# A one-core vision-transformer layer in fp32: position matrix on 128 partitions, tokenizer by four products for three patches, values kept in a place of their own, last row of tiles finished tile by tile

## The chip, the core and the metric

The kernel runs on one core of a Trainium2 chip. A core has a matrix engine (TensorE, PE in the rows, with a weight-load side PEld), a vector engine (VectorE, DVE), a scalar engine (ScalarE, ACT), GpSimd (POOL) and SyncE (SP), which here only issues transfers. The metric is the time of the device for one execution, in microseconds. All data is float32. Each fp32 product of the program is two MATMUL instructions in the trace (one product row in the program's order is `x1`, and `x2` in the profile).

## What is computed

```python
# x: 64 images, 3 x 96 x 96
parts = [x] + [shift2d(x, +-8, +-8) for four diagonal shifts]   # 15 channels
patches = 16x16 patches of concat(parts)                        # 64 x 36 x 3840
h = layernorm(patches) * gamma + beta @ W.T + b                 # 64 x 36 x 192

q, k, v = heads(h @ Wq), heads(h @ Wk), heads(h @ Wv)           # 12 heads of 16
ids = clip(i - j) ; pos_k = (rel @ Wpk)[ids] ; pos_q = (rel @ Wpq)[ids]
scores = q.k + q.pos_k[i,j] + pos_q[i,j].k                      # 64 x 12 x 36 x 36
h = h + softmax(scores / sqrt(48)) @ v @ Wo                     # residual
# then: layernorm, router (lowest 15% of tokens attend, others mix), FFN, layernorm
```

## The kernel before

All engines run hand-written programs with semaphores; the order on each engine is the order of the code. Tokens are 18 tiles of 128 (36 tokens x 64 images), handled as six rows of three tiles (`GRID` = 6, `TPR` = 3).

**Tokenizer** (to 173 us). A patch of 16x16 with four shifted copies is the same as a window of 4 x 4 blocks of 8x8 pixels, of which neighbouring patches share half. `xs` holds the pixels, 12 block rows in seven column pairs, the two halves of a column pair on partitions 0-63 and 64-127. `tok_row(i)` runs, for each of three tiles and each of three or four block rows, six products (`tok_product`, L467: two column positions `s`, three channels) of 128 x 128 weights with 193 moving columns (192 outputs and a sum). Mean and variance of a patch come from the ones column and from sums of squares: ACT squares a block row (`squares`, L1263), DVE sums its channels (`channel_sum`, L887), POOL adds block rows (L1401 to L1409), DVE adds columns (`window_squares`, L895 to L899), PE sums partitions (`tok_squares`, L474), and DVE normalises (`tok_out`, L907 to L921). The gain is multiplied into the weights at the start (`gained`, L867, `centre_in`, L871, L872), and two sums over all weights, one with gamma and one with beta, are made by DVE reductions over 24 and 30 blocks (L929, L933) after POOL's product with beta (L1395).

**Attention, first part** (173 to 289 us). PE transposes the tokens (L509), makes the projected relative table (L534), then q and k for all tiles (L553, 24 units of two products). The position terms are two sets of products. `p2c` (L568): for each pair of key tokens, 128 partitions hold two tokens x 64 images, and 37 columns per head serve both; DVE and ACT each copy one token's half (64 partitions x 432) into `cmat`, which has 64 partitions (L984, L1286). `c2p` (L582): the same with queries; DVE adds each half onto `cmat` (L991, 36 adds), and each pair of rows is sent to a scratch in HBM (L378). Then the values of 18 tiles (L593) are biased by DVE (L998) into a ring of nine tiles inside `ann`; from tile 9 on each needs an earlier transfer to HBM to have left the ring. Sixteen idle products (`keep_clock`) and the zeroing of padding rows follow.

**Attention loop** (289 to 371 us): 32 pairs of images; DVE adds the position block to the scores (L1026), softmax is spread over DVE, POOL and ACT, PE transposes (L615) and multiplies by values (`blend`, L627). Position blocks and values come back from HBM in pairs (L394, L405).

**Rest** (371 us to the end): output projection, layernorm, router, mixing, sparse attention, FFN (L830, L840) and the last layernorm. In the last part DVE and POOL treat a row of three tiles at a time (`final`, `out_norm`, L1049 to L1059, L1435), and SP sends each tile (L448).

## Time and profile before

| | us |
|---|---|
| median of 3 runs | 604.37 (601.33 to 605.29) |
| profiled execution, its span | 604.8 |
| tokenizer, to the last transpose | 173.9 |
| q and k | 177.4 to 211.6 |
| position products and adds | 213.0 to 267.8 |
| values, zeroing, clock products | 267.8 to 289.0 |
| attention loop | 289.0 to 370 |
| rest | 370 to 604.8 |

PE is busy 88% of the span, DVE 60%, ACT 28%, POOL 30%. A busy time is not yet a bound: a stage's bound is the engine whose work follows without gaps in the chain of waits, and the chain of this execution runs on PE for 71% of the span and on DVE for 17%. The granted TensorE clock has two levels, 1.0 (2.4 GHz) and 0.5 (1.2 GHz); its mean over a stretch stands in the table of windows. Mean clock over the span is 0.906.

### The profile page before, as it was taken

The numbers are of one execution on the slowest core, as the hardware profiler recorded it, in microseconds if no ns is written. First come the engines' busy times: TensorE is split into PE (matmuls) and PEld (weight loads), VectorE is DVE, ScalarE is ACT, GpSimd is POOL, SyncE is SP. The second block draws the span as 40 slices with busy tenths as digits, with TensorE's granted clock in tenths as the row PEclk, the third lists the DMA queues.
The fourth block names the chain that finished last, engine by engine and source line by source line (L and its number), as shares of the span: only waits on it lengthen the run. The fifth ranks groups of instructions, "written<-read, shape, count | busy, mean of one in ns | idle before, by whom it ended". The sixth has DMA issues, their size and how long they took to land.

```text
span 604.8 us, 9854 instructions
## 1 busy us (share of the span) xinstructions
PE 531.1 (88%) x4070; PEld 449.5 (74%) x4070; DVE 363.3 (60%) x715; ACT 171.9 (28%) x298; POOL 182.2 (30%) x192
## 2 busy tenths in 40 slices
PE   1949899999989999969999997879979869999991
PEld 1939899999954499858877776766769755777771
DVE  3799753140157455873799994751657848676322
ACT  0501012010011245000277773554413104333320
POOL 1162220220070000000599893341440045333300
PEclk9979899999979955788999999977999957999997
DMA  8992000000000000578244446234400030000000
GB/s 235 252 237 59 1 2 1 0 8 1 1 1 0 1 0 1 116 164 253 50 74 77 80 74 179 68 110 110 83 1 4 2 114 0 26 30 22 21 22 20
DMA packets 56536, 37.75 MB, mean 62 GB/s; under 512 B 30588, under 2 KB 54028, under 8 KB 56396
## 3 DMA queue, kind: packets, MB, share of 16 engines
q1 hardware_dynamic: 52476, 32.95, 23.3%
q10 hardware_dynamic: 3760, 3.69, 2.2%
q8 instruction: 32, 0.52, 0.4%
q0 software_dynamic: 256, 0.49, 0.3%
q14 instruction: 12, 0.10, 0.1%
HBM read 24.05 MB, written 13.07 MB: 61 GB/s over the span
## 4 chain that ended last, share of the span: by engine, by line
PE 71%; DVE 17%; DMA 4%; issue 4%; ACT 1%; POOL 1%; SPq 0%; POOLq 0%; DVEq 0%; ACTq 0%
PE bank L467 16%; PE bank L830 7%; PE bank L553 6%; PE bank L604 5%; PE bank L840 5%; PE bank L568 5%; PE bank L459 5%; DVE arena_x L991 3%; PE bank L703 3%; PE bank L627 2%; PE bank L615 2%; DMA arena_qk<-in_wtok 2%; PE bank L674 2%; DVE arena_qk L895 2%; DVE red L933 2%
## 5 line engine op out<-in xcount | busy, mean ns | idle before, releaser
L467 PE MATMUL bank<-arena_qk,arena_x 128*128 128x193 f32 x792 | 136.5, 335 | 12.9 <-DMA arena_x<-in_x 12.9
L467 PEld LDWEIGHTS bank<-arena_qk,arena_x 128*128 128x128 f32 x792 | 135.1, 196 | 12.9 <-issue 12.9
L1424 POOL TENSOR_TENSOR arena_nn<-arena_nn,st 100x432 f32<-100x432 f32 x32 | 36.5, 1140 | 116.4 <-DVE st L1031 116.2
L830 PE MATMUL bank<-arena_ht,arena_qk 96*128 96x384 f32 x144 | 50.2, 508 | 1.3 <-ACT arena_ht L1326 1.3
L830 PEld LDWEIGHTS bank<-arena_ht,arena_qk 96*128 96x128 f32 x144 | 28.5, 199 | 20.6 <-issue 2.4
L1313 ACT ACTIVATE arena_nn<-arena_nn 100x432 f32<-100x432 f32 x32 | 18.3, 572 | 69.7 <-POOL arena_nn L1424 69.7
L840 PE MATMUL bank<-arena_qk,arena_x 128*128 128x192 f32 x216 | 37.0, 328 | 0.7 <-ACT arena_x L1374 0.7
L840 PEld LDWEIGHTS bank<-arena_qk,arena_x 128*128 128x128 f32 x216 | 35.0, 189 | 2.9 <-ACT arena_x L1374 2.6
L1275 ACT COPY arena_ht<-bank 96x256 f32<-96x256 f32 x18 | 6.1, 369 | 107.9 <-PE bank L509 107.9
L1374 ACT ACTIVATE arena_x<-bank,bf1s 128x384 f32<-128x384 f32 x36 | 20.9, 580 | 55.7 <-PE bank L830 55.7
L907 DVE TENSOR_SCALAR st<-bank 128x3 f32<-128x3 f32 x6 | 1.0, 159 | 58.8 <-PE bank L474 58.7
L553 PE MATMUL bank<-arena_ht,wat 96*96 96x384 f32 x96 | 34.2, 522 | 1.0 <-DVE arena_ring L955 1.0
L604 PE MATMUL bank<-arena_qk 32*36 32x72 f32 x768 | 34.0, 403 | 0.0
L459 PE MATMUL bank<-cs 128*128 128x128 f32 x174 | 30.7, 298 | 1.2 <-ACT arena_ring L1297 0.6
L1430 POOL TENSOR_TENSOR arena_nn<-arena_nn,rs 100x432 f32<-100x432 f32 x32 | 30.9, 964 | 1.6 <-DVE rs L1015 1.1
L568 PEld LDWEIGHTS bank<-bdt,arena_qk 96*128 96x128 f32 x144 | 29.7, 323 | 2.0 <-issue 2.0
L568 PE MATMUL bank<-bdt,arena_qk 96*128 96x111 f32 x144 | 30.0, 412 | 1.4 <-issue 1.4
L459 PEld LDWEIGHTS bank<-cs 128*128 128x128 f32 x174 | 22.7, 190 | 10.8 <-issue 7.1
L1435 POOL TENSOR_TENSOR lnb<-lnb,nhalf 128x3 f32<-128x3 f32 x12 | 10.3, 860 | 66.4 <-DVE lnb L1236 47.4
L553 PEld LDWEIGHTS bank<-arena_ht,wat 96*96 96x96 f32 x96 | 16.8, 176 | 17.9 <-issue 14.7
L1013 DVE TENSOR_REDUCE rs<-arena_nn 100x12 f32<-100x432 f32 x32 | 29.2, 913 | 1.3 <-ACT arena_nn L1313 1.3
L1381 POOL TENSOR_TENSOR rst<-st,nhalf 128x3 f32<-128x3 f32 x6 | 5.2, 860 | 80.4 <-DVE st L912 80.4
(174 smaller groups left out, 966.5 us busy)
## 6 DMA issues: line engine op xcount, KB each, us to landing
arena_x<-in_x SPq DMA_DIRECT2D x8, 576.0 KB, 19.6
c_scratch<-arena_x SPq DMA_DIRECT2D x18, 216.0 KB, 2.6
arena_nn<-c_scratch SPq DMA_DIRECT2D x32, 121.5 KB
arena_qk<-in_wtok SPq DMA_DIRECT2D x5, 576.0 KB, 12.6
chosen_scratch<-arena_nn SPq DMA_DIRECT2D x2, 864.0 KB, 6.5
v_scratch<-arena_nn ACTq DMA_DIRECT2D x6, 288.0 KB, 3.9
arena_ring<-v_scratch SPq DMA_DIRECT2D x48, 36.0 KB
normed_scratch<-arena_nn SPq DMA_DIRECT2D x6, 288.0 KB, 2.8
```

What stands on the lines that cost most here:

```text
L459: pe.matmul(bank[:, b, 0:P], ident, ident, start=True, stop=True)
L467: pe.matmul(bank[:, n % (2 * TPR), 0:D + 1], xs[:, r, c, q0:q0 + 2, :], wg[:, a, s, c, :], start=(first and k == 0), stop=(last and k == 2 ...
L553: mm = pe.matmul(bank[0:HALF, u % 6, 0:CHUNK], wat[:, which, kk, m * HALF:(m + 1) * HALF], ht[:, kk, i * CHUNK:(i + 1) * CHUNK], start=(kk ...
L568: mm = pe.matmul(dst[:, :, m, e, :], ke[:, m, e, 2 * jp:2 * jp + 2, :].rearrange("p t b -> p (t b)"), bdt[:, 1, m, e:6:2, T - 2 - 2 * jp:T ...
L604: mm = pe.matmul(bank[64 * ib:64 * ib + T, GQ * (n % 2) + g, m * 2 * T:(m + 1) * 2 * T], qt[32 * g:32 * g + 32, m, :, 2 * n + ib], ke[32 * ...
L830: mm = pe.matmul(bank[:, 4 + u % 2, 0:CHUNK], wf[:, kk, W1 + k * P:W1 + (k + 1) * P], nt_[:, kk, i * CHUNK:(i + 1) * CHUNK], start=(kk == ...
L840: mm = pe.matmul(bank[:, 6 + n % 2, 0:D], hid[:, i % 3, k, j * P:(j + 1) * P], w2s[:, k, :], start=(k == 0), stop=(k == FF // P - 1))
L1013: dve.tensor_reduce(rs[0:100, n % NR, :], v3(sring[0:100, n % NR, :]), AX.X, ALU.add).then_inc(s_tot, 1)
L1313: act.activation(sring[0:100, n % NR, :], sring[0:100, n % NR, :], ACT.Exp, scale=float((3 * DH) ** -0.5)).then_inc(s_exp, 1)
L1374: act.activation(hid[:, i % 3, k, :], bank[:, 4 + u % 2, 0:CHUNK], ACT.Gelu, bias=bf1s[:, k:k + 1]).then_inc(f1_ready, 1)
L1424: pool.tensor_tensor(sv, sv, mx[0:100, n % NR, :].unsqueeze(2).to_broadcast([100, H, T]), ALU.subtract).then_inc(s_sub, 1)
L1430: pool.tensor_tensor(sv, sv, rs[0:100, k % NR, :].unsqueeze(2).to_broadcast([100, H, T]), ALU.mult).then_inc(s_nrm, 1)
```

## The change

Four edits, made together.

1. **Tokenizer by four products for three patches.** `xs` gets four column sets per block row instead of seven positions: for patches A, B, C of a row of three tiles, two sets serve A and C, two serve the middle. Four products of 128 columns (`u` = 2, 3, 0, 1), each over three channels, replace three tiles x two positions. For that DVE forms differences and sums of pixels in place (`columns`, three operations a block row) and of weights (`paired`, two operations of 579 elements for each of four weight groups); ACT halves one product and DVE combines the four (`tok_out` starts with four more operations on 193 elements). The sums over weights go to PE: `weight_sums`, 30 products with two weight columns (gamma, beta), and no beta product on POOL and no reductions on DVE. The input `x` is padded and has 18432 elements a partition instead of 13824, loaded as one whole piece per chunk (7 transfers, not 14). The relative table's projection (L534) moves between rows 2 and 3 of the tokenizer, its DVE work behind row 2.
2. **Position matrix on 128 partitions.** Heads are split: product m = 0 (six heads) goes to output partitions 0-63, m = 1 to 64-127, one token at a time, 216 columns each. `cmat` is 128 x 36 x 216. One copy takes a bank of 432 columns on 128 partitions; ACT takes even, DVE odd pairs. One add of 128 x 432 does a pair of rows. The scratch write goes in pieces of 216 elements (864 B) per row and image half.
3. **Values in their own place** inside `ax`, 18 tiles, no wait for transfers; three tiles' values are made between p2c and c2p. k is evicted by ACT once (`kt1`), and the masked copies `ke` are made by DVE from it. The first three q/k units run ahead of the last row's transposes. Zeroing of `arg` and `ann` goes from DVE to POOL; the sixteen clock products ahead of the loop are gone; zeros are sent to the scratch before the position rows, not behind them. `wat` and `wos` are loaded into the end of `ax` once rows 0 and 1 of tiles are made.
4. **Last row tile by tile.** The last three tiles get add, moments, power and scaling one by one (`last_sum`, `last_norm`), and the last tile is sent in two halves, by SP and by ACT.

Tokens are numbered so that a tile holds tokens t and t + 3; the blend reads its columns in that order.

```diff
-            def tok_product(n, a, r, first, last):
-                for s in range(2):
-                    for c in range(CH):
-                        pe.matmul(bank[:, n % (2 * TPR), 0:D + 1], xs[:, r, c, q0:q0 + 2, :], wg[:, a, s, c, :], ...)
+            def tok_product(i, u, a, r, first, last):
+                b, c0 = tok_acc(i, u)
+                for c in range(CH):
+                    mm = pe.matmul(bank[:, b, c0:c0 + D + 1], xs[:, slot(r), c, u, :], vw[:, a, u, c, :], ...)
+            def weight_sums(k):
+                pe.wait_ge(s_w[k], 16)
+                for c in range(6):
+                    mm = pe.matmul(bank[0:2, 7, 0:D], gbs[:, 6 * k + c, :], wraw[k][:, c, :], ...)
...
+            def columns(r):
+                dve.wait_ge(sq_ready, o + 1)
+                dve.tensor_tensor(row[:, :, 0, :], row[:, :, 0, :], row[:, :, 1, :], ALU.subtract)
+                dve.tensor_tensor(u2, u2, u3, ALU.subtract)
+                dve.scalar_tensor_tensor(u3, u3, 2.0, u2, ALU.mult, ALU.add)
...
-                for m in range(2):
-                    for e in range(2):
-                        mm = pe.matmul(dst[:, :, m, e, :], ke[:, m, e, 2 * jp:2 * jp + 2, :],
-                                       bdt[:, 1, m, e:6:2, T - 2 - 2 * jp:T - 2 - 2 * jp + WIN], ...)
+            def positions(src, side, t, b, c0):
+                for m in range(2):
+                    mm = pe.matmul(bank[64 * m:64 * m + 64, b, c0:c0 + HALF_C],
+                                   src[:, m, t, :], bdt[:, side, m, :, T - 1 - t:2 * T - 1 - t], ...)
...
-                for par in range(2):
-                    dst = cmat[:, 2 * ip + par, :, :]
-                    dve.tensor_tensor(dst, win(ip + T // 2, par, 0), dst, ALU.add).then_inc(c_ready, 1)
+                dst = cmat[:, 2 * ip:2 * ip + 2, :, :]
+                dve.tensor_tensor(dst, bank[:, (ip + T // 2) % 4, 0:2 * HALF_C], dst, ALU.add).then_inc(c_ready, 1)
...
-                if n >= 9 and n % TPR == 0:
-                    dve.wait_ge(vz_out[n // TPR % 3], 16)
-            keep_clock(16, 6)
```

PE's order from the last tokenizer row to the loop, before (names: `bank` is PSUM, `bdt` the relative tables, `arena_ht` the transposed tokens, `arena_qk` q and k):

```order
L467 MATMUL bank<-arena_qk,arena_x 128x193 x54
L474 MATMUL bank<-ones,arena_nn 128x1 x3
L509 MATMUL bank<-cs,nat 96x128 x12
L534 MATMUL bank<-arena_ring,wat 96x71 x8
L553 MATMUL bank<-arena_ht,wat 96x384 x48
L568 MATMUL bank<-bdt,arena_qk 128x3x37 x72
L582 MATMUL bank<-bdt,arena_qk 128x3x74 x36
L593 MATMUL bank<-wat,arena_ht 128x192 x36
L459 MATMUL bank<-cs 128x128 x16
```

The same place now:

```order
L508 MATMUL bank<-arena_qk,arena_x 128x193 x36
L516 MATMUL bank<-ones,arena_qk 128x1 x3
L558 MATMUL bank<-cs,nat 96x128 x6
L586 MATMUL bank<-arena_ht,arena_x 96x384 x6
L558 MATMUL bank<-cs,nat 96x128 x6
L586 MATMUL bank<-arena_ht,arena_x 96x384 x42
L626 MATMUL bank<-bdt,arena_x 64x216 x72
L616 MATMUL bank<-arena_x,arena_ht 128x192 x6
L626 MATMUL bank<-bdt,arena_qk 64x216 x72
L616 MATMUL bank<-arena_x,arena_ht 128x192 x30
```

The last tokenizer row has 36 products instead of 54 (a middle row 48 instead of 72). The position products are 144 of 216 columns and 64 weight columns, where 72 of 111 and 36 of 222 with 128 weight columns stood.

DVE between two `tok_out`, before (a row in the middle of the tokenizer):

```order
L887 TENSOR_REDUCE arena_nn<-arena_ring 128x448 x2
L895 SCALAR_TENSOR_TENSOR arena_qk<-arena_qk,cs 128x448
L896 SCALAR_TENSOR_TENSOR arena_qk<-arena_qk,cs 128x448
L899 TENSOR_TENSOR arena_nn<-arena_qk 128x384
L907 TENSOR_SCALAR st<-bank 128x3
```

And now:

```order
L943 TENSOR_TENSOR arena_x<-arena_x 128x3x256
L946 TENSOR_TENSOR arena_x<-arena_x 128x3x128
L948 SCALAR_TENSOR_TENSOR arena_x<-arena_x 128x3x128
L953 TENSOR_REDUCE arena_nn<-arena_ring 128x512
L943 TENSOR_TENSOR arena_x<-arena_x 128x3x256
L946 TENSOR_TENSOR arena_x<-arena_x 128x3x128
L948 SCALAR_TENSOR_TENSOR arena_x<-arena_x 128x3x128
L953 TENSOR_REDUCE arena_nn<-arena_ring 128x512
L962 SCALAR_TENSOR_TENSOR arena_qk<-arena_qk,cs 128x512
L963 SCALAR_TENSOR_TENSOR arena_qk<-arena_qk,cs 128x512
L967 TENSOR_TENSOR arena_qk<-arena_qk 128x256
L968 TENSOR_TENSOR arena_qk<-arena_qk 128x128
```

Six `columns` operations have come in for two block rows, and every operation has grown from 448 to 512 elements.

## Rows read from the trace of the kernel before

**Rows 1.** Chain of waits, whole span: start us, length us, engine and line

```profile
41.34 8.25 DVE red L929
...
52.78 10.01 DVE red L933
...
75.07 23.62 PE bank L467 x144
...
100.46 23.62 PE bank L467 x144
...
177.44 34.15 PE bank L553 x96
...
212.99 29.98 PE bank L568 x144
...
267.19 0.62 DVE arena_x L991
...
271.35 7.80 DMA v_scratch<-arena_nn
279.66 5.03 PE bank L593 x28
```

**Rows 2.** Timeline, DVE and PE at the start: start, us, [idle before]

```profile
10.63 1.36 DVE L867 TENSOR_TENSOR arena_qk<-arena_qk,gams 128x1152 f32<-128x1152 f32 x1 [7.08 <-DMA arena_qk<-in_wtok]
12.94 19.53 PE L467 MATMUL bank<-arena_qk,arena_x 128*128 128x193 f32 x108 [12.94 <-DMA arena_x<-in_x]
```

**Rows 3.** Groups of instructions by line and shape, DVE: busy us, mean ns

```profile
L867 DVE TENSOR_TENSOR arena_qk<-arena_qk,gams 128x1152 f32<-128x1152 f32 x5 | 6.8, 1353 | 9.3 <-DMA arena_qk<-in_wtok 9.3
L896 DVE SCALAR_TENSOR_TENSOR arena_qk<-arena_qk,cs 128x448 f32<-128x448 f32 x6 | 4.1, 677 | 0.0
L899 DVE TENSOR_TENSOR arena_nn<-arena_qk 128x384 f32<-128x384 f32 x6 | 3.3, 558 | 0.2
L915 DVE SCALAR_TENSOR_TENSOR nat<-swb,st,bank 128x192 f32<-128x192 f32 x18 | 6.3, 408 | 0.0
L961 DVE TENSOR_TENSOR bdt<-arena_ring,cs 96x426 f32<-96x426 f32 x4 | 3.8, 1008 | 0.0
```

**Rows 4.** Timeline of DVE around one `window_squares` and `tok_out`

```profile
67.72 3.28 DVE L887 TENSOR_REDUCE arena_nn<-arena_ring 128x448 f32<-128x1344 f32 x2
...
74.54 0.69 DVE L895 SCALAR_TENSOR_TENSOR arena_qk<-arena_qk,cs 128x448 f32<-128x448 f32 x1 [3.53 <-POOL arena_qk L1406]
...
76.33 0.15 DVE L907 TENSOR_SCALAR st<-bank 128x3 f32<-128x3 f32 x1
...
78.92 3.28 DVE L887 TENSOR_REDUCE arena_nn<-arena_ring 128x448 f32<-128x1344 f32 x2
```

**Rows 5.** Windows: stretch, length, busy us of PE, PEld, DVE, ACT, POOL, PEclk, DMA

```profile
213.00:243.00 30.00, 30.00 (x145) 30.00 (x146) 15.39 (x17) 15.31 (x17) 0.00 (x0) 0.52 0.00 1
243.00:268.00 25.00, 20.04 (x80) 16.01 (x79) 22.69 (x37) 0.92 (x1) 0.00 (x0) 0.89 0.66 146
285.00:371.00 86.00, 84.00 (x1543) 67.43 (x1544) 73.46 (x131) 54.14 (x96) 66.66 (x64) 1.00 0.43 81
```

**Rows 6.** Groups by line and shape: position adds, blend, sparse-attention logits

```profile
L991 DVE TENSOR_TENSOR arena_x<-bank,arena_x 64x432 f32<-64x432 f32 x36 | 21.8, 605 | 2.1 <-PE bank L582 0.9
L627 PE MATMUL bank<-arena_ring 128*48 128x36 f32 x512 | 17.8, 215 | 0.6 <-ACT arena_ht L1301 0.6
L762 PE MATMUL bank<-arena_qk 96*32 96x36 f32 x256 | 8.0, 322 | 2.0 <-DVE arena_qk L1153 2.0
```

**Rows 7.** Timeline of PE, one blend of the attention loop

```profile
309.62 0.56 PE L627 MATMUL bank<-arena_ring 128*48 128x36 f32 x16
```

**Rows 8.** Page, GB/s in 40 slices of 15.1 us

```profile
GB/s 235 252 237 59 1 2 1 0 8 1 1 1 0 1 0 1 116 164 253 50 74 77 80 74 179 68 110 110 83 1 4 2 114 0 26 30 22 21 22 20
```

**Rows 9.** Timeline, first add of the loop, and DVE at the end of the kernel

```profile
290.12 0.76 DVE L1026 TENSOR_TENSOR arena_nn<-bank,arena_nn 100x432 f32<-100x432 f32 x1 [0.72 <-DVE arena_nn L1004]
...
592.73 0.36 DVE L1233 TENSOR_TENSOR nat<-bank,nat 128x192 f32<-128x192 f32 x1 [1.60 <-PE bank L840]
```

More of the change, by code:

```diff
@@ L589, in _, with values @@
-            for n in range(NT):
+            for u in range(3, 4 * GRID):
+                qk_unit(u)
+            def values(n):
                 if n >= 2:
@@ L595, in _, with p2c_taken @@
                 mm.then_inc(v_ps, 1)
+            def p2c_taken(jp):
+                pe.wait_ge(p2c_dve if jp % 2 else p2c_act, jp // 2 + 1)
+            def positions(src, side, t, b, c0):
+                for m in range(2):
+                    mm = pe.matmul(bank[64 * m:64 * m + 64, b, c0:c0 + HALF_C].rearrange("p (h w) -> p h w", w=T),
+                                   src[:, m, t, :], bdt[:, side, m, :, T - 1 - t:2 * T - 1 - t], start=True, stop=True)
+                return mm
+            pe.wait_ge(bd_ready, 4)
+            for jp in range(T // 2):
+                pe.wait_ge(kt_ready, 2 * max((2 * jp + 1) // GRID + 1, GRID - 1))
+                if 2 <= jp < 4:
+                    pe.wait_ge(q_ready, 2 * GRID - 3 + jp)
+                if jp >= 4:
+                    p2c_taken(jp - 4)
+                for jj in range(2):
+                    mm = positions(kt1, 1, 2 * jp + jj, jp % 4, jj * HALF_C)
+                mm.then_inc(p2c_ps, 1)
+            for n in range(TPR):
+                values(n)
+            pe.wait_ge(q_ready, 2 * GRID)
+            for ip in range(T // 2):
+                u = ip + T // 2
+                if ip < 4:
+                    p2c_taken(u - 4)
+                else:
+                    pe.wait_ge(c_ready, ip - 3)
+                for ii in range(2):
+                    mm = positions(qt, 0, 2 * ip + ii, u % 4, ii * HALF_C)
+                mm.then_inc(c2p_ps, 1)
+            for n in range(TPR, NT):
+                values(n)
             def scores(n):
@@ new lines, in values_out @@
+            def values_out(n):
+                dve.wait_ge(v_ps, n + 1)
+                dve.tensor_tensor(vn[:, n, :], bank[:, 6 + n % 2, 0:D], brow_bc("bv1"), ALU.add).then_inc(vz_ready, 1)
+            for jp in range(1, T // 2, 2):
+                dve.wait_ge(p2c_ps, jp + 1)
+                dve.tensor_copy(cmat[:, :, :, 2 * jp:2 * jp + 2].rearrange("p i h j -> p j h i"),
+                                bank[:, jp % 4, 0:2 * HALF_C].rearrange("p (j h i) -> p j h i", j=2, i=T)).then_inc(p2c_dve, 1)
@@ L993, in _ @@
+            dve.wait_ge(c_ready, T // 2)
             dve.memset(bank[:, 0:2 * GQ, 0:4 * T], 0.0).then_inc(sbank_zero, 1)
[L994 to L998 removed]
+            for n in range(TPR, NT):
+                values_out(n)
             dve.wait_ge(vz_ready, NT)
@@ L1241, in out_norm, with last_sum, last_norm @@
                     centre(2, nat[:, n, :], nat[:, n, :], n).then_inc(y_out, 1)
-            for i in range(GRID + 2):
+            def last_sum(n):
+                dve.wait_ge(f2_ps, n + 1)
+                dve.wait_ge(res_ready, n + 1)
+                dve.tensor_tensor(nat[:, n, :], bank[:, 6 + n % 2, 0:D], nat[:, n, :], ALU.add).then_inc(y_ready, 1)
+                dve.wait_ge(y_ready, n + 1)
+                moments(2, GRID - 1, nat, (n % TPR,))
+                dve.tensor_scalar(lnb[:, 2, n, 2:3], lnb[:, 2, n, 1:2], EPS, None, ALU.add).then_inc(ln3_var, 1)
+            def last_norm(n):
+                dve.wait_ge(ln3_rstd, GRID + n % TPR)
+                centre(2, nat[:, n, :], nat[:, n, :], n).then_inc(y_out, 1)
+            for i in range(GRID + 1):
                 if i < GRID:
@@ L1249, in _ @@
                     out_norm(i - 2)
+            for n in range(NT - TPR, NT):
+                last_sum(n)
+                last_norm(n)
         @block.scalar
@@ L1271, in _ @@
                         squares(r)
+                if i < GRID:
+                    mid_out(i)
+                if i == 0:
+                    act.wait_ge(swc_ps, 5)
+                    act.copy(swc[:, :], bank[0:2, 7, 0:D]).then_inc(swc_ready, 1)
+                if i == GRID:
+                    for u in range(3):
+                        qk_out(u)
                 if i:
@@ L1486, in _ @@
                         residual(n)
+            for n in range(NT - TPR, NT):
+                pool.wait_ge(ln3_var, GRID + n % TPR)
+                pool.tensor_tensor(lnb[:, 2, n, 2:3], lnb[:, 2, n, 2:3], nhalf[:, 0:1], ALU.pow).then_inc(ln3_rstd, 1)
 def kernel(**a):
```

547 lines of the change are left out of this document (297 added, 250 removed).

## Prediction, made blind

> **What bounds the kernel now.** The page says PE 88% busy, but busy time is not the bound in every stage, so I read the chain of waits first, then the windows of each stage, then the groups of instructions for prices, and the timeline where one engine waits for another.
>
> The tokenizer: from 75.07 us a middle row of tiles takes 23.62 us of products, 144 instructions of 164 ns, and the next starts 1.77 us later (squares and transposes): 25.39 us a row, on PE [rows 1]. DVE has slack there. Ahead of that stand two DVE reductions over weights, 8.25 and 10.01 us [rows 1]. So the start is DVE's, the rows are PE's.
>
> q and k: 34.15 us of PE [rows 1], 96 instructions; half of this is at the low clock for the first 6 us, at full clock 31.0 (322 ns each, as 384 columns at the rate above give 326).
>
> Position terms: 213.0 to 267.8 us [rows 1]. The first half (p2c) is 29.98 us for 144 instructions, 208 ns each for only 111 moving columns, at a granted clock of 0.52, with PEld busy for all 30 us [rows 5]: loads of 128 weight columns at 1.2 GHz set the pace, not the copies (DVE and ACT 15 of 30 us). The second half (c2p) is DVE's: 36 adds of 605 ns [rows 6], 22.7 busy us of 25 [rows 5].
>
> Then 22.3 us pass between the last add (267.8) and the first add of the loop (290.1) [rows 1, 9]: 7.80 us of them are a value transfer leaving the ring, the rest values, clock products and zeroing. From there to the end are 604.8 - 290.1 = 314.7 us, in which the change touches only the last row of tiles.
>
> **The change part by part**, as a time line of the new kernel against the profiled 604.8 us (0.07% over the median of the runs, 604.37; I make no correction).
>
> *Prices on DVE.* Two-input operations: 558 ns for 384 elements, 1353 for 1152 [rows 3], so 1.035 ns an element: 768 elements 0.96 us, 579 0.76, 256 0.43, 128 0.29. The form with a scalar: 677 ns for 448 and 408 for 192 [rows 3], so 0.61 for 384, 0.74 for 512. The channel sum is 1.64 us for 1344 inputs [rows 4], 1.88 for 1536. `columns` is then 0.96 + 0.56 + 0.61 + 0.1 for two waits = 2.2 us a block row.
>
> *Start.* DVE's list up to the first normalised row: five gains 6.8, four centre additions 3.0 (576 elements each), eight `paired` 6.1, five `columns` 11.0, five channel sums 9.4, two `window_squares` of 2.1 each: 40.5 us. It begins at 10.6, with the first weights [rows 2]. The first pixels landed at 12.9 [rows 2]; the first piece of x is now a third larger, so about 15.8, plus ACT's table load and square to 18.6: some 5 us of waiting. POOL's chain of three additions made DVE wait 3.53 us [rows 4], 4.0 at 512 elements. Bias copy 0.7, `tok_out` 4.3 (below). Sum: 10.6 + 40.5 + 5 + 4 + 0.7 + 4.3 = 65. PE's row 2 needs two more `columns` and a sum, 6.3 us: 71.5; on PE itself row 1 starts when block row 4 is in columns (52.8) and with a few us at low clock ends at 72.5, plus 1.2 of transposes. So row 2 starts at 73.7 instead of 75.07: what the reductions give (18 us) is eaten by `columns`, `paired` and the larger input. The input itself, 13.4 MB by my count of shapes at the 235 to 252 GB/s of the first slices [rows 8], is complete at about 57 us, ahead of each use by this list. Bounds: nothing waits but the pixels, 68; each waits once more for POOL, 80.
>
> *Rows.* A middle row has 96 instructions: 15.75 + 1.77 = 17.5 us on PE. DVE now has two `columns` 4.4, two sums 3.8, the wait for POOL 4.0, window squares 2.1, `tok_out` 2.7 (76.33 to 78.92 and a wait [rows 4]) plus four operations on 193 elements 1.6: 18.6 us. DVE becomes the bound of these rows by 1 us. The four blocks of the relative table add 5.2 us of DVE behind row 2 (four of 1.008 [rows 3] and four small), of which PE's lead hides about a us. Row 3 starts at 91.2, row 4 at 115, row 5 at 132.3; it has 72 instructions, 11.8 + 0.6, and ends at 144.7. Transposes 2.4 and 24 q/k units 31.0 follow; the three units ahead of the last transposes cover the 3 us of the last `tok_out`. End of q and k: 178.1, before 211.6. Gain 33.5 (with 73.7 above).
>
> *Positions.* Each side has 144 instructions of 216 columns, at 164 ns per 193 columns 184 ns: one after another 26.4 us a side. That is more than the adds now take (18 of 0.6 = 11) and than the copies (18 of 0.9, as 15.39 us for 17 [rows 5], on two engines = 8), so PE sets the end. The question is whether the two halves of output partitions run at once. For: the blend (L627) alternates products to partitions 0 and 64. Its 16 instructions take 0.56 us from the first start to the last end [rows 7], one lasts 215 ns [rows 6], so they start (0.56 - 0.215)/15 = 23 ns apart. One after another 36 columns need 31 ns at the rate above, and a load of 48 weight columns 39 (208 ns for 128, halved for full clock). Both must overlap with the neighbour's. Against: L762, with four blocks of 32 partitions, 256 instructions in 8.0 us, 31 ns each [rows 6], just the serial rate; its operands are strided, the blend's are not, and the positions' are not. I take the nearer geometry, 64 partitions and whole rows: halves overlap, 13.2 us a side. The price of the other end is 26.4.
>
> The Trainium skill, TensorEngine Tiling (Array Packing), section Tiling Modes, says that with at most 64 weight columns the array works as two tiles that load and multiply independently. By that page the stage is 13.2 us a side, by L762's row 26.4; L627's row is on the page's side.
>
> The clock: at 0.52 p2c stayed for 30 us with its weight loads as the limit [rows 5]; the loop's small products hold 1.00 [rows 5]. The new loads are 64 columns under 216 moving ones, so products follow each other without gaps, and I take full clock. Three tiles of values between, 2.0. So c2p starts at 193.3 and its last add is at 207.1.
>
> *To the loop.* On PE and DVE: bank zeroing 0.8, 15 tiles of 0.72 (7 in 5.03 [rows 1]) 10.8, one score product and its wait 1.2: 219.9. But the position block must go to HBM and back first: 4.0 MB, with 1.8 MB of values beside it. Slices of this stage moved up to 253 GB/s [rows 8], but in pieces of 3456 B; now 864 B. Bounds: 240 GB/s, 24 us; 150 GB/s, 38 us. I take 26, near the upper rate since the input's 1536 B pieces had 235 to 252 [rows 8]. First block back and added: 193.3 + 1.5 + 26 + 3 = 223.8. The transfer is now late by 4 us, where before it hid behind DVE's adds. Zeros for the scratch, 1.8 MB, are out of the way earlier.
>
> *Loop and rest* as before. DVE adds from a block in another order of the same 432 elements. *Tail:* behind the last product (add at 592.73 [rows 9]) one tile's statistics and scaling replace three's, 1.3 us, and the last transfer is half a tile with nothing queued ahead: 2.5 us in all (1 to 4). 314.7 - 2.5 = 312.2.
>
> Sum: 223.8 + 312.2 = **536**.
>
> **The rivals.**
> *Halves do not overlap.* c2p starts at 206.5 and ends at 232.9; the transfer keeps up (4.0 MB in 26 us); the loop's first add comes at 232.9 + 0.6 + 0.8 + 10.8 + 1.2 = 246.3: 558.5. L762 speaks for it. Chance 0.25.
> *Transfers or DVE give back more.* C at 150 GB/s puts the first block at 235.8: 548. Or the DVE list waits for POOL in each row as well as working, 22 us a row: 550. The second has the row of 3.53 us behind it, already counted once. Together 0.15.
> *Low clock with overlap.* 26.4 a side at 1.2 GHz: first add near 246.5, 559. For it: p2c now. 0.06.
> *Slower.* The position products run at the clock of today's p2c and one after another: 288 x 368 ns = 106 us where 56 stood. First add at 178.1 + 106 + 2 + 0.6 + 0.8 + 10.8 + 1.2 = 299.5: 611.7. It decides from 360 ns an instruction on; the products are twice as many columns as before, which only saves DVE and ACT work. Against it: nothing in the new loads is longer than the streaming. 0.04.
>
> **How the numbers follow.** Forecast 0.50, with its own range 526 to 546 (start 68 to 80 partly absorbed, transfer 24 to 31). The range 521 to 562 takes in the rival of serial halves, the transfer, the rows and the low clock with overlap, and leaves out some 0.15 to both sides. About 1% is what a measurement can tell from no change: over 1% faster 0.95, within 0.01, slower 0.04.
>
> **What would show it.** Right: row starts of products 18 to 19 us apart with PE idle about 1 us a row and DVE in the chain; q and k end near 178; position products in pairs, 72 in some 13 us, PEclk 1.0; the first loop add released by a transfer of c_scratch. Wrong: position instructions 184 ns apart (serial); a clock of 0.5 in that stage; row starts over 20 us apart; PE idle ahead of row 1 beyond 53 us.

## The result, and the profile after

The changed kernel takes 517.8 us (median of 6 runs, 517.1 to 519.9) against 604.2 for the kernel before on the same chip: a ratio of 0.8574, 95% interval 0.8552 to 0.8596. The forecast was 536.0 with a range of 521 to 562. The direction and the largest step held, but the gain is 86 us and not 68, and the time lies below the range. The profiled execution spans 515.9 us (device time 517.75, some 1.8 us of it outside the span); I compare spans, 604.8 and 515.9.

On the page of the changed kernel PE is busy 90% of the span, DVE 67%. Its 40 slices of 12.9 us, clock and rate (before: [rows 8]):

```profile
PEclk9996999999999999999999999799989669999999
...
GB/s 334 432 273 0 2 71 1 1 0 3 1 138 0 1 112 265 147 62 79 84 85 69 192 41 138 114 132 28 0 3 2 45 90 1 48 23 19 17 19 39
```

The input comes at up to 432 GB/s, where the slices before had 235 to 252 [rows 8], and the clock is nearly full in all but five of the slices. The chain of waits (start, length, what), to be held against [rows 1]:

```profile
47.10 7.16 PE bank L508 x24
55.10 12.00 PE bank L508 x72
68.87 15.73 PE bank L508 x96
86.92 1.55 PE bank L570 x16
88.47 15.78 PE bank L508 x96
106.02 15.73 PE bank L508 x96
123.52 11.80 PE bank L508 x72
137.08 3.89 PE bank L586 x12
142.36 27.09 PE bank L586 x84
169.46 13.32 PE bank L626 x144
185.19 13.32 PE bank L626 x144
200.48 9.14 PE bank L616 x52
```

L508 are the tokenizer's products, L586 q and k, L626 the positions, L616 the values. DVE's two weight reductions are gone from the chain; rows 2 to 5 start 19.6 us apart (with the relative table's product L570 between), then 17.55 and 17.5, where there were 25.39 [rows 1]; a side of positions takes 13.32 us at full clock, where p2c took 29.98. The timeline of DVE and PE where the loop begins (before: [rows 9]):

```profile
211.59 0.66 DVE L1117 TENSOR_TENSOR arena_nn<-bank,arena_nn 100x432 f32<-100x432 f32 x1 [1.31 <-PE bank L663]
...
210.38 1.06 PE L663 MATMUL bank<-arena_qk 32*36 32x72 f32 x24 [0.78 <-DVE arena_x L1075]
```

The first addition is released by PE's scores, not by a transfer. And DVE's work on the last tile:

```profile
511.10 0.35 DVE L1337 TENSOR_TENSOR nat<-bank,nat 128x192 f32<-128x192 f32 x1
...
512.90 0.38 DVE L1150 TENSOR_SCALAR nat<-nat,lnb 128x192 f32<-128x192 f32 x1 [0.66 <-POOL lnb L1609]
```

From the last product's sum to the end it is 515.9 - 511.10 = 4.8 us, before 604.8 - 592.73 = 12.1 [rows 9].

By stage, forecast and measured: row 2 of tiles starts at 73.7 and 68.87 (-4.8); from there to the end of q and k 104.4 and 100.6 (-3.8); from there to the start of c2p 15.2 and 15.7 (+0.5); from there to the first addition of the loop 30.5 and 26.4 (-4.1); from there to the end 312.2 and 304.3 (-7.9). Together -20.1, which is 536.0 - 515.9. The experiments go through these one by one.

### The profile page after: what moved, and what is told of

It reads as the page before. It is cut to its first block, busy times and chain, and to the rows that moved or that the text cites. A ratio compares the mean times of both kernels' runs of the same rounds, so it can differ in the third digit from the quotient of the medians.

```text
span 515.9 us, 9593 instructions
## 1 busy us (share of the span) xinstructions
PE 463.3 (90%) x3906; PEld 373.0 (72%) x3906; DVE 346.3 (67%) x759; ACT 171.8 (33%) x308; POOL 179.3 (35%) x194
## 4 chain that ended last, share of the span: by engine, by line
PE 78%; DVE 14%; DMA 3%; ACT 2%; issue 2%; POOL 1%; POOLq 0%; SPq 0%; DVEq 0%
PE bank L508 15%; PE bank L890 9%; PE bank L900 6%; PE bank L586 6%; PE bank L663 6%; PE bank L626 5%; PE bank L494 4%; PE bank L763 3%; PE bank L686 3%; PE bank L674 2%; PE bank L616 2%; PE bank L845 2%; PE bank L714 2%; PE bank L734 2%; DMA arena_ht<-in_wtok 2%
## 5 line engine op out<-in xcount | busy, mean ns | idle before, releaser
L508 PE MATMUL bank<-arena_qk,arena_x 128*128 128x193 f32 x528 | 93.5, 339 | 3.0 <-DVE arena_x L948 3.0
L508 PEld LDWEIGHTS bank<-arena_qk,arena_x 128*128 128x128 f32 x528 | 91.3, 199 | 4.6 <-issue 4.6
L900 PEld LDWEIGHTS bank<-arena_qk,arena_x 128*128 128x128 f32 x216 | 35.0, 189 | 2.9 <-ACT arena_x L1499 2.6
L1519 POOL TENSOR_TENSOR arena_qk<-arena_nn 128x512 f32<-128x512 f32 x6 | 8.3, 1389 | 79.3 <-DVE arena_nn L953 79.3
L586 PE MATMUL bank<-arena_ht,arena_x 96*96 96x384 f32 x96 | 31.3, 487 | 0.0
L1368 ACT ACTIVATE arena_ring<-arena_x 128x1536 f32<-128x1536 f32 x12 | 17.6, 1484 | 36.0 <-DVE arena_nn L953 29.9
L494 PE MATMUL bank<-cs 128*128 128x128 f32 x142 | 26.9, 304 | 0.7 <-ACT arena_ring L1422 0.5
L586 PEld LDWEIGHTS bank<-arena_ht,arena_x 96*96 96x96 f32 x96 | 15.6, 164 | 14.6 <-issue 14.6
L663 PEld LDWEIGHTS bank<-arena_qk 32*36 32x36 f32 x768 | 23.2, 207 | 2.8 <-DVE arena_x L1075 1.0
L1070 DVE TENSOR_SCALAR arena_qk<-arena_x,cs 96x384 f32<-96x384 f32 x24 | 11.9, 543 | 19.6 <-ACT arena_x L1381 15.2
L1122 DVE TENSOR_REDUCE st<-arena_nn 100x12 f32<-100x432 f32 x32 | 23.5, 734 | 1.1
```

The lines of the kernel that those rows point to most:

```text
L494: pe.matmul(bank[:, b, 0:P], ident, ident, start=True, stop=True)
L508: mm = pe.matmul(bank[:, b, c0:c0 + D + 1], xs[:, slot(r), c, u, :], vw[:, a, u, c, :], start=(first and c == 0), stop=(last and c == CH - 1))
L586: mm = pe.matmul(bank[0:HALF, u % 6, 0:CHUNK], wat[:, which, kk, m * HALF:(m + 1) * HALF], ht[:, kk, i * CHUNK:(i + 1) * CHUNK], start=(kk ...
L663: mm = pe.matmul(bank[64 * ib:64 * ib + T, GQ * (n % 2) + g, m * 2 * T:(m + 1) * 2 * T], qt[32 * g:32 * g + 32, m, :, 2 * n + ib], ke[32 * ...
L900: mm = pe.matmul(bank[:, 6 + n % 2, 0:D], hid[:, i % 3, k, j * P:(j + 1) * P], w2s[:, k, :], start=(k == 0), stop=(k == FF // P - 1))
L1122: dve.tensor_reduce(mx[0:100, n % NR, :], v3(sring[0:100, n % NR, :]), AX.X, ALU.max).then_inc(s_max, 1)
```

## Experiments

Each is the changed kernel with one edit, unless said otherwise. "First addition" is DVE's first of the attention loop (211.59 in the changed kernel), "last sum" that of the last tile (511.10).

**The start: is it how x is loaded?** Two edits, one halving the partitions of a transfer, one shortening its contiguous pieces from 12 KB to 2 KB:

```diff
-            eng.dma_start(xs[:, NB - r1:NB - r0, :, :, :], x[:, NB - r1:NB - r0, :, :, :])
+            for h in range(2):                                  # e1_x_halves
+                eng.dma_start(xs[64 * h:64 * h + 64, NB - r1:NB - r0, :, :, :], x[64 * h:64 * h + 64, ...])
+            for c in range(CH):                                 # e2_x_2kb
+                eng.dma_start(xs[:, NB - r1:NB - r0, c, :, :], x[:, NB - r1:NB - r0, c, :, :])
```

> The changed kernel with each piece of the input x sent as two transfers of 64 partitions (as before the change), pieces still 12 KB long a partition. Theory A (the input came at 432 GB/s because its pieces are long): the rate of the second slice stays over 400 GB/s, the first pixels are there before 9 us, row 2 of tiles starts at 68.9, time as the changed kernel, 518. Theory B (it came fast because a transfer covers 128 partitions): the rate falls to 235 to 250 GB/s as in the kernel before, row 2 starts at 72 to 74, time 521 to 523.

> The changed kernel with each piece of the input x sent as three transfers, one a channel, so that the contiguous runs are 2 KB (1.5 KB before the change, 6 or 12 KB in the changed kernel); all 128 partitions in each. Theory A (length of the runs makes the rate): second slice 250 to 330 GB/s, first pixels 1 to 4 us later, row 2 starts 1 to 4 us later, time 519 to 522. Theory B (128 partitions make the rate): rate over 400, time 518. A third, that the start does not depend on the input at all in this range since DVE's list sets it: lower rate, but row 2 within 0.5 us of 68.9.

e1: 521.9 us, ratio 0.8656 [0.8614, 0.8698]. e2: 524.5, 0.868 [0.8641, 0.872]. Windows of the first 30 us (stretch, length, busy PE, PEld, DVE, ACT, POOL, clock, DMA share, GB/s), first the changed kernel, then e1, then e2:

```profile
0.00:15.00 15.00, 4.10 (x13) 1.52 (x13) 5.23 (x10) 4.25 (x3) 0.32 (x6) 1.00 0.89 347
15.00:30.00 15.00, 15.00 (x78) 12.13 (x79) 14.73 (x16) 2.97 (x2) 0.00 (x0) 1.00 1.03 433
```

```profile
0.00:15.00 15.00, 2.66 (x9) 1.13 (x10) 2.83 (x6) 2.77 (x2) 0.32 (x6) 1.00 0.88 204
15.00:30.00 15.00, 13.97 (x68) 10.66 (x66) 14.20 (x16) 2.97 (x2) 0.00 (x0) 1.00 1.04 281
```

```profile
0.00:15.00 15.00, 4.00 (x12) 1.41 (x12) 3.00 (x6) 2.37 (x2) 0.32 (x6) 1.00 0.88 338
15.00:30.00 15.00, 12.28 (x59) 10.05 (x60) 14.33 (x15) 4.42 (x4) 0.00 (x0) 1.00 1.05 388
```

The DMA engines are equally busy (0.88 and 1.04) and move two thirds as much when the pixels come in transfers of 64 partitions: 281 GB/s against 433, a rate between those of theory A and theory B. The number of transfers does not explain it: e2 has three times as many, with all partitions, and keeps 388, a tenth less. In the changed kernel DVE begins its gains at 9.87 us, and nothing holds it up after that until row 1 starts. Where it waits instead, in e1 and then in e2:

```profile
12.34 1.36 DVE L928 TENSOR_TENSOR arena_qk<-arena_ht,gbs 128x1152 f32<-128x1152 f32 x1 [11.20 <-DMA arena_ht<-in_wtok]
```

```profile
15.43 0.96 DVE L944 TENSOR_TENSOR arena_x<-arena_x 128x768 f32<-128x768 f32 x1 [5.96 <-ACT arena_ring L1369]
```

In e1 DVE waits for no pixel: its first weights land 2.5 us later, and it waits 0.6 us for the next ones. In e2 it waits for ACT's first square, and so for the first pixels (the square starts at 13.91 us, and at 7.62 in the changed kernel). Row 1 of tiles starts at 50.23 in e1 and 49.93 in e2, against 47.10; row 2 at 71.70 and 70.33, against 68.87. The start is better read at row 1: in the runs that leave it alone row 1 starts at 46.96 to 47.40 and row 2 at 67.35 to 68.87, since the first 24 instructions of row 1 take 5.67 to 7.16 us. Row 1 was forecast at 52.8, so 3.1 of the 5.7 us that I missed there hang on transfers of 128 partitions. But e2 costs 2.8 us at nearly the full rate: what counts is when the first pieces land, not the mean rate.

**Is what remains of the start DVE's?** DVE works without a gap from 9.87 to 47 us. This edit gives four of its five gain multiplications (1.35 us each) to ACT, as 24 products with a scale per partition:

```diff
-            gained(1)            # also 4, 2, 0: DVE
+            def gained_act(k):   # ACT, between its squares
+                act.wait_ge(s_w[k], 16)
+                for c in range(6):
+                    dst = vwk[:, k, c, 0:D] if k < 4 else wgc[:, c // CH, c % CH, :]
+                    act.mul(dst, wraw[k][:, c, :], gbs[:, 6 * k + c, 0:1]).then_inc(ga_ready, 1)
```

> The changed kernel with four of the five gain multiplications of the start (1.35 us each on DVE, 5.4 us) made on ACT, which is idle for 4 to 9 us between its squares there, as 24 products of 192 elements with a scale per partition (about 0.3 us each). In the changed kernel's trace DVE works without a gap from 9.87 to 47.1, when PE starts row 1. Theory A (DVE's own work sets the start, and the input is in time): row 1 starts 4 to 5.5 us earlier, the first addition of the loop is at 206.5 to 208 and the span at 511 to 512, ratio to the kernel before about 0.847. Theory B (the input sets it, as my prediction had it at 240 GB/s; at the measured 430 it would be over by 32 us): DVE shows waits for the pixels of 3 to 5 us, and row 1 starts within 1.5 us of 47.1. It computes the same result, and would be faster than both kernels by theory A.

512.96 us (5 runs), ratio 0.8483 [0.8437, 0.8528]; the interval does not touch that of the changed kernel. Its chain, up to row 2 of tiles:

```profile
42.18 5.84 PE bank L509 x24
48.86 12.00 PE bank L509 x72
62.63 15.73 PE bank L509 x96
```

Row 1 starts 4.9 us earlier, as theory A has it. Row 2 (62.63) and the first addition (205.35) come 6.2 earlier; the other 1.3 us are the first 24 instructions again (5.84 us, not 7.16). DVE waits for nothing but the first weights until 43 us (its next wait is for POOL), so behind these weights the input at 430 GB/s is off the path. The span is only 1.4 shorter (514.5), as the rest behind the first addition took 4.8 us more in this execution, the scatter treated below; the medians, 512.96 against 517.8, differ by 4.8. Against e13, which ran beside it on the same chip with the first addition at 211.26, it is 7.2 us. This is the fastest version here.

**How near is DVE to the bound of the rows?** Three useless additions of 384 elements a row (1.74 us), at three places of DVE's row: ahead of the output work (e8), behind the tiles' centring (e9), right ahead of the wait for POOL's sums (e13).

```diff
+            def probe(k):
+                for _ in range(k):
+                    dve.tensor_tensor(prb[:, :], prb[:, :], prb[:, :], ALU.add)   # each waits for the one before
...
+                        probe(3)                      # e13
                         window_squares(i + 1)
+                probe(3)                              # e8
                 tok_out(i)
+                probe(3)                              # e9, inside tok_out
                 dve.wait_ge(trstd, i + 1)
```

> The changed kernel with three useless additions of 384 elements on DVE (0.56 us each, each waiting for the one before, 1.8 us in all) ahead of the tokenizer's output work in each of the six block rows. It measures how near DVE is to the bound of these rows: the changed kernel has row starts 17.5 us apart with PE gap-free. Theory A (DVE's row is 17.6 us too, with the wait for POOL in it, so it has no slack): rows become 19.4 us apart once the lead (about 5 us) is used up, so PE waits about 4 rows x 1.8 - 5 = 2 to 4 us in the rows, and the last row's end is 1.8 later: span +3 to +6 us, 519 to 522. Theory B (DVE has slack of over 2 us a row): row starts stay 17.5 us apart and only the last tok_out is later, +0 to +2 us. Theory C (no slack and no lead): +10.8 us, 527.

> The changed kernel with the same three useless additions on DVE (1.8 us in each of the six block rows) as in the run before, now placed where DVE waits 3.95 us for POOL's square root. Ahead of the output work they made PE wait 4.1 us ahead of row 4 and the first addition of the loop came 4.4 us later (215.97 against 211.59). Theory A (the wait for POOL is idle time that can be filled, so DVE's own work is 13.6 us of a 17.6 us row): PE never waits, the first addition of the loop stays at 211.6 and the span at 516. Theory B (the wait is no true slack, since something else in DVE's row shifts with it): first addition at 214 to 216, as in the run before.

> The changed kernel with the three useless additions (1.74 us of DVE a row) now right ahead of DVE's wait for POOL's sums of squares, which is idle for 3.96 us in each row. In the run before they lay behind the tiles' variances, where DVE had waited only 0.1 us, so that run did not fill the wait it was meant for: DVE's row grew from 17.60 to 19.08 us, PE waited 3.38 us and the first addition of the loop came at 215.47. Theory A (the 3.96 us are slack, DVE's row is 13.6 us of work and a chain of three operations on POOL): the wait shrinks to 2.3 us, rows stay 17.5 to 17.6 us apart, the first addition of the loop stays at 211.6 (within 0.7). Theory B (DVE and POOL share something, so POOL's operations beside DVE's grow): the wait stays above 3 us, first addition at 213 to 216.

e8: 524.9 us, ratio 0.8685 [0.865, 0.8719]; its chain shows a wait of PE ahead of row 4 (put down as issue, and of the length by which DVE's rows fell behind), and the first addition comes at 215.97 (+4.4, though row 2 had started 1.5 us earlier in this execution):

```profile
104.58 4.12 issue
108.70 17.43 PE bank L510 x96
```

e9: 523.3, 0.8674 [0.8625, 0.8722], first addition 215.47. I had misplaced it: that wait of DVE is covered by the centring and only 0.1 us long. e13: 520.1, 0.8596 [0.8544, 0.8648], rows start without a wait and the first addition is at 211.26. DVE at that place, first of the changed kernel, then of e13:

```profile
71.44 0.75 DVE L962 SCALAR_TENSOR_TENSOR arena_qk<-arena_qk,cs 128x512 f32<-128x512 f32 x1 [3.97 <-POOL arena_qk L1524]
...
89.04 0.75 DVE L962 SCALAR_TENSOR_TENSOR arena_qk<-arena_qk,cs 128x512 f32<-128x512 f32 x1 [3.95 <-POOL arena_qk L1524]
```

```profile
67.08 3.64 DVE L1010 TENSOR_TENSOR probe<-probe 128x384 f32<-128x384 f32 x3
71.89 0.75 DVE L964 SCALAR_TENSOR_TENSOR arena_qk<-arena_qk,cs 128x512 f32<-128x512 f32 x1 [1.17 <-POOL arena_qk L1536]
...
90.26 0.75 DVE L964 SCALAR_TENSOR_TENSOR arena_qk<-arena_qk,cs 128x512 f32<-128x512 f32 x1 [1.17 <-POOL arena_qk L1536]
```

DVE's row is 89.04 - 71.44 = 17.60 us, PE's 17.5: they are level. At the two places outside the wait the 1.74 us lengthen the row in full or nearly so (19.28 and 19.08) and PE waits when its lead is gone. In the wait they are free in time, but only because PE's lead over DVE takes up what is left: three additions that take 1.74 us alone take 3.64 beside POOL's, and DVE's row is 18.37 us, 0.8 longer. By time e13 is theory A, by mechanism theory B has a part.

**Positions: where does the overlap come from?** e6 writes both products of a token to partitions 0 to 63, e5 issues four to one half and then four to the other (and waits for the copies of two banks at a time):

```diff
-                    mm = pe.matmul(bank[64 * m:64 * m + 64, b, c0:c0 + HALF_C] ...
+                    mm = pe.matmul(bank[0:64, b, c0:c0 + HALF_C] ...             # e6_one_half
...
-                for jj in range(2):                                              # e5_half_order
-                    mm = positions(kt1, 1, 2 * jp + jj, jp % 4, jj * HALF_C)
+            for m in range(2):
+                for k in range(4):                                               # tokens 2 jp to 2 jp + 3
+                    mm = pe.matmul(bank[64 * m:64 * m + 64, ...], src[:, m, t, :], bdt[:, side, m, ...])
```

> The changed kernel, with the position products of four tokens issued as four to output partitions 0 to 63 and then four to 64 to 127, instead of alternating token by token. In the changed kernel 72 products of a side (two recorded instructions each) took 13.32 us, 185 ns a product, and one after another they would take 368 ns each (26.5 us a side). Theory A (products start in program order and one can start as soon as its half of the output partitions is free): of eight products, three of a half run alone, the fourth beside the first of the other half, so eight take six slots of 368 ns and a side takes 19.9 us. Both stages together +13.2 us, span 529. Theory B (the two halves have queues of their own, so order doesn't matter): 13.3 us a side and span 516. Theory C (overlap comes only for pairs that read the same token): none, 26.5 us a side, span 542.

> The changed kernel, with both products of a token written to output partitions 0 to 63, in the old alternating order. The products of the second half of the heads overwrite those of the first, so the scores that follow are wrong, with the same amount of work everywhere else; the upper partitions of four banks are zeroed at the start. This measures the overlap by itself. If the two halves of output partitions are what lets two products run at once, each product takes 368 ns, a side 26.5 us, both stages +26.4 us together, span about 542. If products of 64 weight columns are simply twice as fast as my serial price, a side stays at 13.3 us and the span at 516. My forecast's rival that the halves do not overlap priced it at +22.5 us.

e6: 547.4 us, ratio 0.9043 [0.9016, 0.907]. e5: 526.3, 0.8705 [0.8673, 0.8737]. Chains, e6 and then e5:

```profile
169.34 26.45 PE bank L627 x144
195.78 2.41 PE bank L617 x12
198.19 26.45 PE bank L627 x144
```

```profile
169.37 17.71 PE bank L635 x144
187.08 2.40 PE bank L616 x12
189.49 15.09 PE bank L635 x144
```

The same products with the same 64 weight columns take 26.45 us a side in one half and 13.32 in two. All of the 26.2 us is on the path: the first addition is at 237.74. In groups of four it is 17.71 and 15.09, with PE waiting for nothing within either, between theory A (19.9) and B (13.3): overlap depends on the order of the program. Perhaps a product can start beside the other half's when more than one stands ahead of it; no run shows that, nor why the two sides differ.

**The matrix's way through DRAM.** Each write issued a second time, to another tensor, in pieces of 864 bytes (e10) or of 3456 (e11):

```diff
+                    sp.dma_start(cdb[:, i:i + 4, m * HALF_C:(m + 1) * HALF_C], <the same source>)   # e10, [B, T, HT_COLS]
+                    sp.dma_start(cdb[m, :, i:i + 4, :], <the same source>)                          # e11, [2, B, T, HALF_C]
```

> The changed kernel with each write of the position matrix to DRAM issued a second time, into another DRAM tensor, in the same pieces of 864 bytes; the reads of the loop wait for both. It asks how far from the path the transfer of the matrix is, which my prediction had on the path (26 us for 3.98 MB in such pieces, 153 GB/s). From the changed kernel's trace: writes from 187.49 on, reads issued at 206.87, first addition of the loop at 211.59, released by PE. Theory A (153 GB/s is the rate of such pieces): 7.96 MB take 52 us, first addition at about 243. Theory B (about 250 GB/s, what the stage showed at its busiest, is the limit): 9.7 MB with the values, 39 us, first addition at about 228, span 532. Theory C (some 430 GB/s as for the pixels, so there was much room): 22.6 us, first addition at 214 to 216, span 519.

> As the run before (the position matrix written twice), with the second copy laid out in DRAM so that each partition writes one piece of 3456 bytes instead of four of 864. The sources are the same. Theory A (short pieces are what costs): the second copy adds half of what it added in the run before or less, so the first addition of the loop lies nearer to 211.6. Theory B (bytes per transfer and its 64 partitions set the rate, not the length of the pieces): the same time of the first addition as in the run before, within 1.5 us.

e10: 536.9 us, ratio 0.8897 [0.8843, 0.895]. e11: 533.3, 0.8837 [0.8788, 0.8885]. Timeline of e10 at the first addition, and windows of e10 and e11:

```profile
229.79 0.61 DVE L1121 TENSOR_TENSOR arena_nn<-bank,arena_nn 100x432 f32<-100x432 f32 x1 [19.85 <-DMA arena_nn<-c_scratch]
...
187.00:225.00 38.00, 28.07 (x250) 23.19 (x246) 15.93 (x34) 0.00 (x0) 0.00 (x0) 0.88 0.91 244
```

```profile
187.00:225.00 38.00, 27.68 (x248) 22.84 (x244) 15.78 (x33) 0.00 (x0) 0.00 (x0) 0.88 0.92 249
```

228.85 in e11 against 229.79: the length of the pieces is worth at most a microsecond for 4 MB, and both stages run at some 245 GB/s, as theory B had it. SyncE's queue in the changed kernel, its writes and its first reads:

```profile
187.49 14.84 SPq L415 DMA_DIRECT2D c_scratch<-arena_x  x18
206.87 1.62 SPq L425 DMA_DIRECT2D arena_nn<-c_scratch  x4
```

From the first issue of a write to the first of a read it is 19.4 us, and from 187 to 207 us the whole core moves 239 GB/s. A first read takes 3.2 us until its addition starts (226.58 to 229.79 in e10), so by this estimate the block is there at 210.1, 1.5 us ahead of PE's scores: the transfer is just covered.

**The fillers ahead of the loop**, which the change dropped:

```diff
             pe.wait_ge(vz_ready, NT)
+            keep_clock(16, 6)
             pe.wait_ge(sbank_zero, 2)
```

> The changed kernel with the 16 filling products ahead of the loop restored (96 recorded instructions of 128 columns on PE, which only keep it busy). The change removed them. In the kernel before they lay between the values and the first scores. The changed kernel's full clock holds from 53.21 to 329.69 without them. Theory A (PE is the path to the loop now, and the fillers keep up no clock that is not up anyway): the first addition of the loop comes later by their length, 2.0 to 3.9 us (16 products of 128 columns recorded in 1.98 us elsewhere), and nothing is given back: span 518 to 520. Theory B (the transfers of the position matrix decide when the loop starts, with PE waiting for them): no change, 516. Theory C (they pay for themselves by a better clock later): below 516.

522.2 us, ratio 0.865 [0.8602, 0.8698]. Its chain, from the last values on:

```profile
199.19 9.13 PE bank L616 x52
208.75 3.84 PE bank L494 x32
```

The fillers take 3.84 us on PE, and the first addition comes at 213.73, at full clock both times. That is only 2.1 us later than without them, but this execution was 1.3 us ahead when the last values began (199.19 against 200.48). From there to the first addition it is 14.5 us instead of 11.1: the fillers cost 3.4, near the upper end of theory A, and nothing is given back.

**The end.** e3 sends the last tile whole, e4 finishes the last row's three tiles together as before (with the last tile in halves), and e7 is the kernel *before* with this part of the change alone:

```diff
-                    sp.dma_start(out[:, T - 1 - TPR, :], nat[0:B, n, :])                    # e3: one transfer of 96 KB,
-            act.dma_start(out[:, T - 1, :], nat[B:P, NT - 1, :])                            #     as for the other tiles
...
-            for n in range(NT - TPR, NT):                                                   # e4: final(GRID - 1),
-                last_sum(n)                                                                 #     out_norm(GRID - 1)
-                last_norm(n)
```

> The changed kernel with the last tile sent in one transfer by SyncE, as the other 17, not in two halves of 64 partitions. Theory A (whole-tile transfers of 96 KB run at 47 GB/s, 2.1 us each, since they use few of the transfer engines, and the half form runs at 200): the time from the last scaling to the end grows from 2.6 to about 4.2 us, the kernel by 1.6. Theory B (queueing only: the halves' form is no faster): within 0.3 us of the changed kernel.

> The changed kernel with the last three tiles finished together, as before the change, and the last tile still sent in two halves. Theory A (three transfers of 2.1 us in a row behind the last scaling made the old tail): from the last product to the end 5.15 us in the changed kernel grow to about 3.8 (statistics, power, three scalings) + two whole tiles of 2.1 + 0.8 + 1.5 = 9.5 to 10.5 us, so 4.5 to 5.5 us slower. Theory B (my recorded sum: the row's statistics are 1.3 us of 2.5): 1.3 to 2 us slower.

> The kernel before with the last edit alone: the last row's three tiles are summed, normalised and sent one by one, and the last tile in two half transfers on two queues. The prediction priced this at 2.5 us (1 to 4). The two traces show 12.1 us from the last product's sum to the end before and 5.2 after, 7.0 less. Theory A (what the two traces show is all of it and comes from the edit): the stretch from the last sum to the end is 5 to 5.5 us and the time 597 (ratio about 0.988). Theory B (the prediction's price; the other 4.5 us belong to another part of the change or to the state of the queues): stretch 9.5, time 601.5.

e3 520.3 (0.862 [0.8585, 0.8655]), e4 524.7 (0.8675 [0.8617, 0.8733]), e7 594.9 (0.9845 [0.9808, 0.9881]). From the last sum to the end: 4.8 us in the changed kernel, 518.5 - 511.87 = 6.6 in e3, 523.3 - 513.08 = 10.2 in e4, 12.1 before, 595.7 - 590.73 = 5.0 in e7. So tile-by-tile work brings 5.4 us and the two half transfers 1.8, and the edit alone brings all of it to the kernel before.

**Scatter.** From the first addition to the last sum these kernels run nearly the same instructions (e4 in another order at the end). The profiled executions took 302.6 us before, 299.5 after, and between 298.0 (e11) and 305.2 (e8) in the others. The window of one stage (DVE does the same 93 instructions in the same 25.56 us, the clock is 0.85 and 0.92) shows what differs, for the kernel before

```profile
370.50:417.30 46.80, 38.16 (x191) 33.17 (x192) 25.56 (x93) 21.05 (x50) 14.53 (x8) 0.85 0.34 110
```

and for the changed kernel

```profile
292.00:337.00 45.00, 36.31 (x191) 30.06 (x192) 25.56 (x93) 21.11 (x51) 16.14 (x8) 0.92 0.37 116
```

Stretches at the lower clock come at other places and lengths in every execution; 3.1 us of the profile's gain I put down to them, though no run here controls the clock. They lie right behind the loop: the stretch from 370.45 to 413.50 before takes 43.05 us at a clock of 0.87, that from 292.06 to 331.60 after 39.54 at 0.98, with DVE busy for 25.18 us in both; and e8, which has the changed kernel's code there, takes 43.07 us at 0.87. The medians carry an uncertainty of this size too: most of those of the changed kernel's edits lie about 1 to 5 us on the slow side of what the stage that they touch explains (e11's lies 1.8 on the fast side). Why nearly all lie on one side stays open. I therefore read each edit by its stage and use medians only where the difference is larger.

## Why the prediction was right and wrong

- **Start, the wait for pixels: wrong.** The step had the first pixels at "about 15.8", from a larger piece at the old rate, and "some 5 us of waiting". The transfers of before had 64 partitions each, those of the change have 128; the rate is 433 GB/s, the first square starts at 7.62 us and DVE waits for no pixel. By e1 3.1 us of this hang on the partitions. The list of DVE work (40.5 us, measured 41) and its being the bound of the start were right (e14).
- **Rows: mechanism nearly right, two terms mis-sized.** DVE's row was put at 18.6 and measures 17.60, since consecutive operations overlap by some 0.1 us (a block row with its sum is 3.88, I had 4.1; `tok_out` 3.8, I had 4.3). The relative table was put at 5.2 us and takes 3.0: [rows 3] has 1008 ns for an operation of the blocks, and it takes 593 here. With both, DVE's row is a tenth of a microsecond longer than PE's 17.5, which PE's lead covers, and no wait appears; e8 shows what my forecast described, once 1.7 us are added. Two slips in the sum hid part of the miss, since both made the forecast too short: the relative table's product on PE was put at nothing and makes one row 19.6 us instead of 17.5, and from row 4 to row 5 the sum has 17.3 us (115 to 132.3), less than the step's own bound of 18.6.
- **Positions: right.** 13.2 a side forecast, 13.32 measured, at full clock. The rule from the Trainium skill, TensorEngine Tiling (Array Packing), section Tiling Modes, that up to 64 weight columns leave two tiles independent, is borne out by e6 against the changed kernel (26.45 us and 13.32), though by e5 the order of the program bears on it too. e6 gives the rival its exact price, 26.45 a side.
- **To the loop: wrong, in the transfer.** The step set two paths side by side, PE's through values and scores (26.6 us behind the start of c2p) and the matrix's through HBM (1.5 + 26 + 3 = 30.5), and took the longer. The term of 26 us failed: from the first write to the first read it is 19.4. The rate was right (239 GB/s in these 20 us, 245 by e10), but the 26 us had the 1.8 MB of values beside the 4.0 MB of the matrix, and at 239 GB/s only 4.8 MB move in 20 us, so about 1 MB of the values leaves later. PE's path is the longer one: PE releases the first addition, 26.4 us behind the start of c2p.
- **Tail: mechanism right, size wrong.** "2.5 us in all (1 to 4)" measures 7.3. I gave 1.3 us to DVE's operations for two tiles, and they bring 1.0 (from the last sum to the last scaling 2.8 us before, 1.8 after); I gave 1.2 to the transfers, and they bring 6.3. SyncE's queue in the kernel before, whose last scaling starts at 595.52:

```profile
595.93 1.80 SPq L448 DMA_DIRECT2D out<-nat  x3
```

  Three transfers of 96 KB land in the 8.9 us from there to the end; after, two of 48 KB are left, in 2.6 us from 513.31. The rest of the last term, 3.1 us, I put down to scatter of the clock.
- **Range.** All four misses went the same way: three terms had a wait that did not come (for pixels, for DVE, for the transfer), and the tail's gain was counted too small. The range had a lower end only 15 us below the forecast, and the rivals were all on the slow side.

Of the rivals, serial halves would have given +26 us (e6), the transfer back on the path +18 (e10 with double the bytes), DVE over its bound some +6 (e8, from the start of row 2 to that of row 5): none is hit here, and two are near (DVE's row and the transfer).

## What to carry to other kernels

Where a change turns transfers of 64 partitions into transfers of 128, price the bytes anew instead of at the rate of the old ones. When the longer of two paths decides a step, price in each only what must have passed before the path ends, not all that moves beside it. And at a kernel's end count the transfers that queue behind the last operation, not only the operations.

## What the runs showed of the hardware

- With 128 partitions a transfer the input came at 433 GB/s, with the pixels in transfers of 64 at 281 (e1), with the DMA engines as busy; cutting pieces from 12 KB to 2 KB cost 10% (e2), and 864 or 3456 bytes to DRAM made no difference beyond 1 us in 4 MB (e10, e11).
- fp32 products of 64 weight columns and 216 moving ones start 184 ns apart (a recorded instruction) within one half of the output partitions and run beside those of the other half: 92 ns each in alternation, and 105 to 123 ns in groups of four (e5).
- DVE's addition of 384 elements takes 0.58 us alone and 1.21 beside POOL's additions (e13), and in the changed kernel's start 1.53 instead of 0.56 (but the operation of 768 elements just ahead of it, beside a POOL addition too, took its usual 0.94):

```profile
38.04 1.53 DVE arena_x L946
```
